# Third layer's first two input tiles rounded ahead of the second layer's last y and last combining steps

**Profile.** One profiled execution on the slowest core, in us unless ns is written; L12 is line 12 of the kernel. 1 busy time (PEld: TensorE's weight loads), 2 busy tenths in 40 slices (PEclk: granted clock), 3 DMA queues, 4 the chain that ended last, 5 costly groups with the idle time before them and its releaser, 6 DMA issues.

```text
span 530.3 us, 7615 instructions
## 1 busy us (share of the span) xinstructions
PE 440.9 (83%) x1918; PEld 286.3 (54%) x1919; DVE 451.8 (85%) x768; ACT 242.4 (46%) x470; POOL 211.4 (40%) x245
## 2 busy tenths in 40 slices
PE   0777616999999999963578999997799999999987
PEld 0655403566656556531565667664465655665655
DVE  3999886889999999997678999676998979998974
ACT  4211333444444466533644445554357856632321
POOL 4434003887666666558518556178001100000000
PEclk9989756999999999995559999996999999999998
DMA  8993100231111111126587232230000000000000
GB/s 258 434 431 117 40 0 20 76 95 59 40 40 40 40 40 40 40 80 216 186 323 303 88 109 89 85 89 0 2 0 0 0 1 0 11 10 20 10 12 20
DMA packets 20759, 45.89 MB, mean 87 GB/s; under 512 B 3137, under 2 KB 14274, under 8 KB 20226
## 3 DMA queue, kind: packets, MB, share of 16 engines
q1 hardware_dynamic: 15458, 32.80, 16.7%
q0 software_dynamic: 4128, 11.80, 7.6%
q10 hardware_dynamic: 1152, 1.05, 0.6%
HBM read 37.39 MB, written 8.26 MB: 86 GB/s over the span
## 4 chain that ended last, share of the span: by engine, by line
PE 49%; DVE 32%; issue 7%; DMA 5%; ACT 3%; POOL 3%; DVEq 1%; SPq 0%; ACTq 0%; POOLq 0%
PE psA L655 14%; PE psB L655 13%; PE psY L655 12%; PE psH L603 5%; DVE spare L1330 3%; DVE later L1290 3%; DVE big L1496 2%; PE psX L603 2%; DVE qs L1477 2%; DVE acc L1304 2%; DMA xg<-c_rows,token_of 1%; DVE later L1321 1%; DMA v_cb<-side_in 1%; DVE both_b L1523 1%; DVE spare L1321 1%
## 5 line engine op out<-in xcount | busy, mean ns | idle before, releaser
L655 PE MATMUL psA<-big,xgT 128*128 (+3 forms) x220 | 85.5, 500 | 1.7 <-ACT xgT L977 1.6
L655 PE MATMUL psB<-big,xgT 128*128 (+3 forms) x220 | 81.9, 483 | 0.0
L655 PE MATMUL psY<-big,hT_b 128*128 (+3 forms) x280 | 68.5, 386 | 1.5 <-ACT hT_b L990 0.8
L655 PEld LDWEIGHTS psB<-big,xgT 128*128 128x128 f32 (+1 forms) x220 | 36.9, 168 | 36.1 <-issue 25.9
L655 PEld LDWEIGHTS psY<-big,hT_b 128*128 128x128 f32 (+1 forms) x280 | 51.2, 194 | 8.0 <-issue 1.5
L977 ACT ACTIVATE xgT<-psX 128x256 f32<-128x256 f32 (+1 forms) x55 | 20.8, 378 | 72.5 <-PE psX L603 72.5
L655 PEld LDWEIGHTS psA<-big,xgT 128*128 128x128 f32 (+1 forms) x220 | 34.0, 169 | 25.4 <-issue 15.7
L1304 DVE RECIPROCAL acc<-acc 128x256 f32<-128x256 f32 x24 | 41.8, 1742 | 1.2 <-POOL acc L439 1.0
L586 POOL TENSOR_TENSOR v_cb<-ek,ratio (+1 forms) x16 | 10.9, 700 | 79.1 <-ACT ek L1244 77.6
L459 POOL DMA_INDIRECT xg<-c_rows,token_of x23 | 25.0, 1087 | 38.9 <-DVE token_of L1412 27.6
L439 POOL TENSOR_TENSOR acc<-acc,ratio 128x256 f32<-128x256 f32 x24 | 24.2, 1009 | 39.5 <-DVE acc L1298 39.3
(11 more groups left out here) (272 smaller groups left out, 1025.3 us busy)
## 6 DMA issues: line engine op xcount, KB each, us to landing
big<-w_in SPq DMA_DIRECT2D x3, 4096.0 KB, 27.3
big<-w_in SPq DMA_DIRECT2D x6, 704.0 KB, 9.4
spare<-w3q_in POOLq DMA_DIRECT2D x12, 256.0 KB, 3.0
ys<-y_b SPq DMA_DIRECT2D x23, 128.0 KB, 1.8
big<-w_in SPq DMA_DIRECT2D x3, 768.0 KB, 11.6
big<-w_in SPq DMA_DIRECT2D x6, 352.0 KB, 3.8
big<-w_in SPq DMA_DIRECT2D x3, 384.0 KB, 5.1
x_tok<-x_in SPq DMA_DIRECT2D x1, 1024.0 KB, 9.5
```

What stands on the lines that cost most here:

```text
L655: mm = pe.matmul(ps, a, b, start=(i == 0), stop=(i == len(terms) - 1))
```

**Timings so far.**

| what | before |
|---|---|
| median of three runs | 532.67 us (531.74 to 533.72) |
| the profiled execution: its time, its span | 531.91 us, 530.3 us |
| busy: VectorE, TensorE matmul, ScalarE, GpSimd | 451.8, 440.9, 242.4, 211.4 us |
| granted TensorE clock, slice 28 of 40 (358 to 371 us) and its two neighbours, in tenths | 6; 9 and 9 |

**Reference program.**

```python
base = jax.nn.sigmoid(r) * (num / jnp.maximum(den, 1e-08))   # r is x; num and den don't depend on x
c = base * (0.8 + 0.2 * tf)

# second layer, end of the mixture
out = jnp.take(oe, jnp.minimum(flat, E * C - 1), axis=0)
out = out * (gate * keep.astype(x.dtype))[:, None]
return (out + shared).reshape(b, sl, d)

# third layer
def _reorder_quantize_x(x, idx):
    scale = jnp.max(jnp.abs(x)) / GLOBAL_DIV
    xr = (x / scale)[:, idx]
    scale_x = jnp.max(jnp.abs(xr), axis=1, keepdims=True) / FP8_MAX
    qx = _fp8(xr / scale_x)
    return (qx, scale_x, scale)
...
qx, sx, sc = _reorder_quantize_x(xf, up_reorder_index)
g = _qlinear(qx, sx, sc, w_gate, up_reorder_index, out_idx=down_reorder_index)
u = _qlinear(qx, sx, sc, w_up, up_reorder_index, out_idx=down_reorder_index)
t = jax.nn.silu(g) * u
qt, st, sct = _reorder_quantize_x(t, down_reorder_index)
y = _qlinear(qt, st, sct, w_down, down_reorder_index)

x = x + _L1_ffn_ref(_L1_cond_ref(x, ...), ...)
x = x + _L2_ffn_ref(_L2_cond_ref(x, ...), ...)
```

**Modification.** On VectorE, the rounding of x of tile 0 no longer stands behind the last `add_y` of the second layer, and the whole of `only_x(1)` comes ahead of that `add_y` and of the last four combining steps. On ScalarE, the four sigmoids that read those combined tiles move behind `abs_x(1)`, the silu of tile 0 and the copy of tile 1's transpose. On GpSimd, both splits of the down weights come ahead of `make_c` of tiles 4 to 7. No instruction is added or taken out in the source.

```diff
-            for r, tiles in enumerate(((0, AHEAD), (AHEAD, TILES))):
-                with pool.Fori(*tiles) as t:
-                    make_c(2, t)
+            with pool.Fori(0, AHEAD) as t:
+                make_c(2, t)
+            for r in range(2):
                 split_down(r)
+            with pool.Fori(AHEAD, TILES) as t:
+                make_c(2, t)
...
             abs_x(0)
             keep_xT(S23, 0, first=True, dst=xT_h)
-            for t in range(AHEAD, TILES):
-                sigmoid_x(t, gather_used, TILES + t + 1)
             abs_x(1)
             silu(S23, 0, silu_w, F2, first=True, scale=col(x_scale, 0))
             keep_xT(S23, 1, dst=xT_h)
+            for t in range(AHEAD, TILES):
+                sigmoid_x(t, gather_used, TILES + t + 1)
             abs_h(0, F2)
...
             divide_by_scale(first_x, x_divided)
-            add_y(S1, T1 - 1, TILES - 1)
             dve.wait_ge(x_abs, 1)
             link(first_x.add())
             first_x.subtract().then_inc(S23.x_copied, 1)
+            only_x(1)
+            add_y(S1, T1 - 1, TILES - 1)
             dve.wait_ge(S1.y_sb, T1)
             for t in range(AHEAD, TILES):
                 combine1(t)
-            only_x(1)
             h_and_x(0, H2, X2, 2)
```

**Outcome.** New time over old: 1.0035, so close to no change.

The changed kernel is slower. Its median is 534.48 us (22 runs, 532.63 to 536.02) against 532.54 us for the kernel before (22 runs of the same comparison, 530.52 to 534.06). The ratio is 1.0035 with a 95% interval of 1.0024 to 1.0046, about 1.9 us.

The account below looks back on a forecast made before the run. One chain through x, gate, up and VectorE's h of tile 0 sets the pace; 1.4 - 0.5 - 0.3 = 0.6 us, plus 0.3 for the clock, gives 0.9 us gained: 531.8 us, between 530.0 and 533.3 us.

Parts of the forecast that it names:

- The clock: TensorE's gate and up of tile 0 ran at a lowered clock; a shorter gap may gain nothing to two us, 0.3 taken.
- The gain of 1.4 us from the earlier first transpose: At the layer boundary, x of tile 0 rounded during the last y lets TensorE's transpose follow at once: about 1.4 us gained.
- 0.3 us for GpSimd's products (`c` of tiles 4 to 7) beside the rounding of h of tile 0: GpSimd's products beside VectorE's h of tile 0, and tile 1's rounding write beside GpSimd's work: 0.3 us lost.
- 0.5 us from ScalarE's two table loads and four sigmoids: Ahead of the absolute value of h of tile 0, 3.9 us more on ScalarE, about 0.5 us reaching VectorE.
- The way to the other side: Two table loads and four GpSimd products each strike VectorE's h of tile 0 fully: 2.5 us against 1.4 gained, about 533.8 us.

**Why the prediction was wrong.**

The forecast was 0.9 us faster; the measured kernel is 1.9 us slower. Two names are needed: in the third layer, x of a tile is the rounded input that TensorE transposes, and h of a tile is VectorE's product of gate and up, one per tile. The main cause is the granted clock of TensorE in the stretch from h of tile 1 to h of tile 2: 0.81 of full speed after the change against 1.00 before, 9.00 us against 7.45 us, 1.55 us of the 2.11 us that the trace shows. It fell because TensorE paused 3.23 us instead of 2.21 us for x of tile 2. That this is the cause is shown by the run in which 18 idle transposes were put into the pause and nothing else changed: VectorE was as late as without them, the stretch was back at 7.46 us and clock 1.00, and the kernel took 533.03 us, against 534.48 us without them.

- **The clock.** This is the step that failed most. The prediction took whatever the start of h of tile 0 gains or loses to reach the end at its own length. It counted the clock only as a gain of 0.3 us, from less idling ahead of tile 0, and put a fall behind h of tile 0 at nothing. The gain did not come: from the first transpose to h of tile 0 the changed kernel took 7.52 us, against 7.39 us before. And VectorE's delay behind h of tile 0 made the pause for x of tile 2 grow by 1.02 us, the clock fell, and another 1.55 us was lost. In all six profiles this stretch is one of two: 7.45 or 7.46 us at clock 1.00, or 8.99 to 9.01 us at 0.81, with nothing between. The Trainium skill (TensorE: Matmul & The Clock Gate, section "What's actually happening") says that the clock is gated by how busy TensorE has been recently. The run with the filled pause agrees.
- **The gain of 1.4 us from the earlier first transpose.** The path was right, its size was not: the transpose came 0.59 us earlier, and h of tile 0 came 0.46 us earlier. The prediction moved the add and write of x of tile 0 forward at the lengths that they had before, 0.42 and 0.50 us. At their new place they lie beside GpSimd's weight split and took 1.50 and 1.36 us. With the splits held until this x was written, they took 0.42 and 0.43 us, the transpose came another 1.00 us earlier, and h of tile 0 1.96 us earlier (10.66 against 12.62 us from the start of the stretches); that kernel took 532.42 us.
- **0.3 us for GpSimd's products (`c` of tiles 4 to 7) beside the rounding of h of tile 0.** This term was undersized: three of VectorE's instructions took 0.27, 0.44 and 0.32 us more, 1.03 us in all. The Trainium skill (SBUF — State Buffer, section "SBUF: two separate sides") describes VectorE and GpSimd as sharing one pair of ports, locked for a whole instruction, when a VectorE instruction has two SBUF inputs while the GpSimd one reads SBUF, or runs in a two-port mode. The trace agrees in kind: instructions of those kinds were stretched (0.88 to 1.32 us), while VectorE's maximum over 256 columns, with a single tensor input, took 0.41 us beside GpSimd as without it, and GpSimd's four products took 3.56 us where those of tiles 0 to 3 took 2.83 us.
- **0.5 us from ScalarE's two table loads and four sigmoids.** The size was right and the way of adding was not. With GpSimd's products cut to one column each (533.20 us), VectorE waited 0.53 us for ScalarE; in the changed kernel it waited for ScalarE not at all, because GpSimd had already made it later than that. The two holds run side by side, so the longer one counts, not the sum. Together the two terms were 0.8 us in the forecast and 1.02 us in the trace: near, but by two errors that partly cancel.
- **The way to the other side** named the two ScalarE loads and GpSimd's products in full, at 533.8 us. The products were part of the cause; the clock behind them was missing, and the time ended higher, at 534.48 us.

What stays open: at which pause the clock falls. In this stretch it stayed up behind 2.82 us with the products cut, and fell behind 2.84 us when the kernel before had its second weight split moved ahead and these products moved late (534.88 us). Elsewhere in the changed kernel it fell at a pause of 2.16 us, ahead of the first transpose: the y product in front of it ran at the upper clock, the two transposes behind it took 0.69 us against 0.44 us at the third one. So the length of the pause alone does not decide. Each kernel was profiled once, so it isn't settled how often ScalarE's new order alone would cost the clock; the run with the products cut was 0.8 us slower than before in its median, where its own trace shows 0.31 us.

**What to carry to other kernels.**

Moving work earlier on one engine also moves it beside other work: cost each instruction at its new place, with what GpSimd does there, and not at its old length. When one engine delivers later, look for the TensorE pause that grows behind it, since a pause that lets the granted clock fall costs more than its own length: here 1.02 us more of pause cost another 1.55 us behind it. Holds on the same stretch by different engines did not add here (1.03 and 0.53 us made 1.02 us); find the one that ends last, and expect the next one when it is removed.

**What the runs showed of the hardware.**

- Work that makes TensorE earlier can lose the gain at the next pause. In the changed kernel with its weight splits held until x of tile 0 was written, gate and up of tile 0 ran at the upper clock for the most part (0.84 in the stretch against 0.61 before) and h of tile 0 came 2.42 us earlier than before. TensorE then paused 4.16 us instead of 2.21 us, the clock fell to 0.81 in the stretch behind that pause, and at h of tile 2 only 0.27 us was left.
- The same pause can go either way: near the end of the kernel, behind a pause of 1.11 us in both executions, the same y product took 5.41 us before and 3.72 us after.
- VectorE instructions can take more than double beside GpSimd's: four combining steps took 1.81 us before, and 4.29 us with the second weight split moved beside them; an add over 256 columns took 0.42 us before, and 1.50 us beside a split in the changed kernel.
- In the changed kernel a change of ScalarE's function table cost 1.3 us in all: the copy ahead of it ended at 371.52, the load ran for 1.28 us from 371.55, and the first sigmoid started at 372.84.
